# One context square per pair behind the roundings, one mix of each pair on VectorE, first mixes in two halves

**Trace summary.** The page is one execution under the profiler, slowest core; times in us unless marked ns, Lnnn a source line. Parts: engine busy times, 40 slices in busy tenths (PEclk is TensorE's granted clock), DMA queues, the critical chain, the costliest instruction groups (busy, mean ns, idle before and its releaser), DMA issues.

```text
span 110.5 us, 1927 instructions
## 1 busy us (share of the span) xinstructions
PE 103.3 (93%) x659; PEld 82.3 (74%) x659; DVE 78.7 (71%) x162; ACT 71.3 (64%) x115; POOL 56.1 (51%) x102
## 2 busy tenths in 40 slices
PE   6999999998799999989969999998999999999990
PEld 6988777855468459439848998656689999999870
DVE  0267967747959859968994342583989998888871
ACT  5243775793379587856995618968488766777500
POOL 7823598888888898899489387302100000000000
PEclk9999999999999999999999999999999999999999
DMA  3999999699700983693000000000299200000002
GB/s 90 250 292 269 411 415 389 191 393 392 276 9 0 298 296 154 180 419 153 0 0 0 6 0 0 0 0 12 85 341 384 109 0 0 0 0 0 0 6 83
DMA packets 4573, 16.31 MB, mean 148 GB/s; under 512 B 605, under 2 KB 1515, under 8 KB 4307
## 3 DMA queue, kind: packets, MB, share of 16 engines
q1 hardware_dynamic: 4419, 15.95, 40.9%
q10 hardware_dynamic: 144, 0.23, 0.7%
HBM read 15.93 MB, written 0.25 MB: 146 GB/s over the span
## 4 chain that ended last, share of the span: by engine, by line
PE 65%; DVE 17%; ACT 9%; issue 5%; ACTq 0%; DVEq 0%
PE ring L878 6%; PE ring L880 6%; PE ring L879 6%; PE ring L745 5%; PE misc_ps L616 4%; PE score_ps L700 4%; ACT square_junk L994 4%; PE score_ps L896 4%; PE attn_ps L769 4%; PE ring L671 3%; PE score_ps L908 3%; PE score_ps L912 3%; PE score_ps L909 3%; DVE probs L1257 3%; PE ring L672 3%
## 5 line engine op out<-in xcount | busy, mean ns | idle before, releaser
L1128 ACT ACTIVATE keyproj<-ring 128x896 f32<-128x896 f32 x16 | 14.7, 920 | 8.6 <-PE ring L880 8.5
L769 PEld LDWEIGHTS attn_ps<-wkq_space,mixT 128*112 128x112 f32 x128 | 14.2, 177 | 2.6 <-issue 2.6
L769 PE MATMUL attn_ps<-wkq_space,mixT 128*112 128x128 f32 x128 | 15.2, 276 | 0.1
L878 PE MATMUL ring<-hT_hi,w_hi 128*128 128x448 f32 (+2 forms) x36 | 14.1, 392 | 0.2
L879 PE MATMUL ring<-hT_lo,w_hi 128*128 128x448 f32 (+2 forms) x36 | 12.6, 349 | 0.0
L880 PE MATMUL ring<-hT_hi,w_lo 128*128 128x448 f32 (+2 forms) x36 | 12.6, 349 | 0.0
L538 POOL TENSOR_TENSOR w_lo<-w_full,w_hi 128x256 fp32r<-128x256 f32 x16 | 11.7, 730 | 1.3
L1476 DVE TENSOR_TENSOR keyproj<-keyproj,ctx_space 128x896 f32<-128x896 f32 x11 | 11.9, 1085 | 0.0
L994 ACT ACTIVATE square_junk<-ctx_space 128x1500 bf16<-128x1500 f32 x8 | 11.6, 1448 | 0.3
L986 ACT ACTIVATE mixT<-ring 128x448 f32<-128x448 f32 x15 | 7.1, 549 | 4.8 <-PE ring L745 4.7
L1236 DVE TENSOR_REDUCE row_max<-score_ps 128x8 f32<-128x448 f32 x8 | 5.0, 621 | 5.8 <-PE score_ps L700 5.8
(11 more groups left out here) (191 smaller groups left out, 253.1 us busy)
## 6 DMA issues: line engine op xcount, KB each, us to landing
ctx_space<-in_ctx_dram SPq DMA_DIRECT2D x4, 1500.0 KB, 6.6
ctx_space<-gates_dram SPq DMA_DIRECT2D x1, 1568.0 KB, 8.8
wvo<-in_w_dram SPq DMA_DIRECT2D x3, 512.0 KB, 4.7
wvo<-in_wvo_dram SPq DMA_DIRECT2D x1, 1024.0 KB, 9.4
ctx_head<-in_w_dram SPq DMA_DIRECT2D x2, 512.0 KB, 5.0
wkq_space<-in_wkq_dram SPq DMA_DIRECT2D x2, 256.0 KB, 4.4
wkq_space<-in_wkq_dram SPq DMA_DIRECT2D x1, 512.0 KB, 6.1
mixT<-in_w_dram SPq DMA_DIRECT2D x1, 512.0 KB, 11.2
```

The lines of the kernel that those rows point to most:

```text
L769: last = nc.tensor.matmul(attn_ps[0:ROWS, 0:D], mixT[:, s, :], M[:, s, :], start=(s == 0), stop=(s == HEADS - 1))
L878: nc.tensor.matmul(sums, hi, hT_hi[:, cols], start=True, stop=False)
L1128: nc.scalar.activation(hidden(e), ring[:, 2 * (e % 2):2 * (e % 2) + 2, 0:TOKENS], ACT.Silu).then_inc(S["hidden_ready"], 1)
```

**Old kernel.**

| | value |
|---|---|
| time, median of 3 | 113.18 us (113.02 to 116.33) |
| profiled execution, own time | 112.47 us |
| its span | 110.5 us |
| PE busy | 103.3 us, 93% |
| DVE busy | 78.7 us, 71% |
| ACT busy | 71.3 us, 64% |
| POOL busy | 56.1 us, 51% |
| context squares, L994 on 128x1500 | 8, mean 1448 ns |
| TensorE's granted clock | full speed in all 40 slices |
| PE share of the chain that ended last | 65% |

**Reference program.**

```python
x = x + tanh(g_xattn[0]) * xattn(layernorm(x), ctx, ctx, w_q, w_k, w_v, w_o)
#   scores = q k^T * HEAD_DIM**-0.5 + causal mask (-10000); softmax; weights @ v; @ w_o
x = x + tanh(g_ffn[0]) * ffn(layernorm(x))
#   softmax router over 14 experts, the best 2 kept, 2 shared experts,
#   each silu(rmsnorm(x) * rw @ W1) @ W2
```

**Modification.** The squares of the context are spread: one behind the two roundings of each pair, one behind its exponentials (before, two behind the exponentials and the last one behind the last roundings). The transfer of the second context pair is issued right behind the first. VectorE copies mix C0.1.1, C1.1.1, C2.1.1 and, as before, C3.0.1; ScalarE takes M3, ahead of the first roundings, and VectorE copies M2 earlier. In the first and the last pair the mixes of the first batch run in two halves of the head chunks. The filler products behind the second transposes of the first pair and behind the last transposes are dropped.

```diff
--- before.py
+++ after.py
@@ -80,7 +80,6 @@
 RING_BANKS = 4
 WARM_PRODUCTS = 38
 SPLIT_PRODUCTS = 4
-LAST_PRODUCTS = 6
 FIRST_PRODUCTS = 6
 FOLD_PRODUCTS = 10
 
@@ -102,10 +101,11 @@
 
 
 
-DVE_MIX = f"C{PAIRS - 1}.0.1"
+
+DVE_MIXES = [f"C{t}.1.1" for t in range(PAIRS - 1)] + [f"C{PAIRS - 1}.0.1"]
 SPLIT_JOBS = [j for j in RING_JOBS if j[0] in "AP"]
-ACT_JOBS = [j for j in RING_JOBS if j in SPLIT_JOBS or (j[0] == "C" and j != DVE_MIX)
-            or j in ("K15", "M0", "M1") or (j[0] == "K" and int(j[1:]) % 2 == 0)]
+ACT_JOBS = [j for j in RING_JOBS if j in SPLIT_JOBS or (j[0] == "C" and j not in DVE_MIXES)
+            or j in ("K15", "M0", "M1", "M3") or (j[0] == "K" and int(j[1:]) % 2 == 0)]
 DVE_JOBS = [j for j in RING_JOBS if j in SPLIT_JOBS or j not in ACT_JOBS]
 STACK = SLOT + Q
 
@@ -445,12 +445,12 @@
 
             first_four(0)
             context(0)
+            context(1)
             sp.wait_ge(S["ctx_lo_ready"], 1)
             first_four(1)
             sp.wait_ge(S["w1_scaled_ready"], SHARED)
             sp.dma_start(stage_pair[:, :], A["w1"][:, 6 - SHARED:8 - SHARED, :].rearrange("p e f -> p (e f)"))\
                 .then_inc(S["w1_pair_loaded"], 16)
-            context(1)
             sp.dma_start(w2_whole[:, 0:SHARED, :, :], A["w2_shared"]).then_inc(S["w2_shared_loaded"], 16)
             for n in (2, 3):
                 sp.dma_start(w2_whole[:, n, :, :], A["w2"][:, WHOLE[n] - SHARED, :, :])\
@@ -725,28 +725,32 @@
                             ring[:, bank_of(job), i * P:(i + 1) * P],
                             probs[:, t % 2, h:h + 2, :].rearrange("p h s -> p (h s)"), ident[:, :])
                     last.then_inc(S["ring_filled"], 1)
-                    if t == 0:
+                    if t == 0 and half == 0:
                         keep_warm(FIRST_PRODUCTS, attn_ps[:, 0:P])
 
-            def mix_context(t, bb):
-                cols = slice(bb * Q, (bb + 1) * Q)
-                for n, (weights, moving) in enumerate(((ctx_hi, probs_hi), (ctx_lo, probs_hi),
-                                                       (ctx_hi, probs_lo))):
-                    for half in range(2):
-                        if bb == 0 and n == 0:
-                            pe.wait_ge(S["act_drained"], ACT_JOBS.index(f"P{t}.{half}") + 1)
-                        if bb == 0 and n == 2:
-                            pe.wait_ge(S["dve_drained"], DVE_JOBS.index(f"P{t}.{half}") + 1)
-                    for odd in range(2):
-                        job = f"C{t}.{bb}.{odd}"
-                        if n == 0:
-                            wait_bank_free(pe, job)
-                        rows = slice(odd * SLOT, odd * SLOT + Q)
-                        last = nc.tensor.matmul(ring[:, bank_of(job), 0:8 * Q],
-                                                weights[rows, 2 * t + bb, :], moving[rows, :, cols],
-                                                start=(n == 0), stop=(n == 2))
-                        if n == 2:
-                            last.then_inc(S["ring_filled"], 1)
+            def mix_context(t, bb, halves):
+
+                batch = slice(bb * Q, (bb + 1) * Q)
+                for part in halves:
+                    chunks = slice(4 * part[0], 4 * part[-1] + 4)
+                    for n, (weights, moving) in enumerate(((ctx_hi, probs_hi), (ctx_lo, probs_hi),
+                                                           (ctx_hi, probs_lo))):
+                        for half in part:
+                            if bb == 0 and n == 0:
+                                pe.wait_ge(S["act_drained"], ACT_JOBS.index(f"P{t}.{half}") + 1)
+                            if bb == 0 and n == 2:
+                                pe.wait_ge(S["dve_drained"], DVE_JOBS.index(f"P{t}.{half}") + 1)
+                        for odd in range(2):
+                            job = f"C{t}.{bb}.{odd}"
+                            if n == 0:
+                                wait_bank_free(pe, job)
+                            rows = slice(odd * SLOT, odd * SLOT + Q)
+                            sums = bank(job, 8 * Q)[:, 4 * Q * part[0]:4 * Q * (part[-1] + 1)]
+                            last = nc.tensor.matmul(sums, weights[rows, 2 * t + bb, :],
+                                                    moving[rows, chunks, batch],
+                                                    start=(n == 0), stop=(n == 2))
+                            if n == 2 and part is halves[-1]:
+                                last.then_inc(S["ring_filled"], 1)
 
             def transpose_guard():
                 pe.wait_ge(S["guard_max_ready"], 1)
@@ -788,15 +792,13 @@
 
             for t in range(PAIRS):
                 transpose_probs(t)
-                if t == PAIRS - 1:
-                    pe.wait_ge(S["shifted_ready"], 2 * PAIRS)
-                    keep_warm(LAST_PRODUCTS, score_ps[:, 0, 0:P])
                 if t == 0:
                     pe.wait_ge(S["ctx_lo_ready"], 1)
                 if 0 < t < PAIRS - 1:
                     scores(t + 1, 0)
-                for bb in range(2):
-                    mix_context(t, bb)
+
+                mix_context(t, 0, [[0], [1]] if t in (0, PAIRS - 1) else [[0, 1]])
+                mix_context(t, 1, [[0, 1]])
                 if t + 1 < PAIRS:
                     scores(t + 1, 1)
                 if t < PAIRS - 1:
@@ -1036,19 +1038,20 @@
             nc.scalar.activation(tanh_col[:, :], gate_col[:, :], ACT.Tanh).then_inc(S["tanh_ready"], 1)
             context_squares([0])
             softmax_exp(0, 1)
+            evacuate_own(["M3"])
 
             for t in range(PAIRS):
                 evacuate_own([f"P{t}.{half}" for half in range(2)])
+                context_squares([2 * t + 1])
                 if t == 0:
 
                     act.wait_ge(S["w1_scaled_ready"], 6)
-                if t == PAIRS - 1:
-                    context_squares([7])
                 evacuate_own([f"C{t}.{bb}.{odd}" for bb in range(2) for odd in range(2)])
                 for half in range(2):
                     if t + 1 < PAIRS:
                         softmax_exp(t + 1, half)
-                context_squares([[1, 2], [3, 4], [5, 6], []][t])
+                if t + 1 < PAIRS:
+                    context_squares([2 * t + 2])
 
             def round_rows(part, filled, ready):
 
@@ -1297,13 +1300,16 @@
             evacuate_own(["K11", "K13"])
             softmax_normalise(0, [0])
             softmax_shift(0, [1])
+            evacuate_own(["M2"])
             softmax_normalise(0, [1])
-            evacuate_own(["M2", "M3"])
             dve.wait_ge(S["tanh_ready"], 1)
             for t in range(PAIRS):
                 evacuate_own([f"P{t}.{half}" for half in range(2)])
                 if t + 1 < PAIRS:
                     softmax_shift(t + 1, [0])
+                    if t == 0:
+                        dve.wait_ge(S["w1_scaled_ready"], 6)
+                    evacuate_own([f"C{t}.1.1"])
                     softmax_shift(t + 1, [1])
                     softmax_normalise(t + 1, [0])
                     softmax_normalise(t + 1, [1])
@@ -1311,7 +1317,7 @@
                     dve.wait_ge(S["h_scale_ready"], t)
                     normalised(t - 1).then_inc(S["h_ready"], 1)
                 if t == PAIRS - 1:
-                    evacuate_own([DVE_MIX])
+                    evacuate_own([DVE_MIXES[t]])
                     dve.wait_ge(S["squares_done"], GROUPS + B)
                     nc.vector.tensor_reduce(guard_max[:, 0:1], guard_parts[:, 0:GROUPS], AX.X, ALU.max)
                     nc.vector.tensor_reduce(guard_max[:, 1:2], guard_parts[:, GROUPS:GROUPS + B],
```

**Predicted.** A loop through VectorE, TensorE and ScalarE was taken to bound the kernel around the change, TensorE being 93% busy. Gains of 0.35, 0.1 and 0.2 us, sum 0.65 us off 113.18, gave 112.5 us, range 111.6 to 113.4.

**After the run.** The edit saved 1.0% of the run time.

| | before | after |
|---|---|---|
| time, median | 113.18 us | 111.93 us |
| ratio to before | | 0.990, 95% interval 0.988 to 0.993 |
| profiled execution, own time | 112.47 us | 113.97 us |
| its span | 110.5 us | 111.9 us |

The kernel became 1.1 us faster (0.0098 of 113.18), inside the forecast range and by more than the 0.65 us of the sum. The profiled execution of the kernel after is a disturbed one: TensorE's clock was granted at about half (the 1.2 GHz level) in the fourth of the 40 slices, 8.4 to 11.2 us, after slices in which TensorE was busy to 60, 90 and 70%; the four other executions of that kernel record a mean granted clock of 1.000 and spans of 109.4 to 109.9 us.

What follows compares the result with a forecast made beforehand.

Steps and rivals of the forecast that it cites:

- the sum: Whole kernel: net 0.35 us in the first pair, 0.1 us in second and third, 0.2 us in the last; 0.65 us.
- First pair: Attention's first pair: second remainder directly behind its rounding and narrower products, less a later attention_out; net gain 0.35 us.
- the 0.53 us of the forecast: First pair: second remainder ends earlier, 0.4 us; two of the eight products behind it half as wide, 0.13 us.
- The 0.2 us set against it: First pair: square before the mixes' copies; three copies end near 31.3, attention_out may start 0.2 us later than it could.
- Second pair: Second attention pair: ScalarE rounds about a microsecond sooner, but roundings barely held TensorE; net 0.1 us together with the third.
- TensorE reached the last products 0.12 us after its own earlier ones: Second and third pair: TensorE's gap before the last products is 0.12 us, so earlier roundings gain little; net 0.1 us.
- Third pair: Third attention pair, forecast with the second: earlier roundings, VectorE's new 0.6 us copy falls into idle time; net 0.1 us.
- Last pair: Last attention pair: remainders run without a gap behind VectorE's own residual; split mixes and dropped filler give 0.2 us.
- The later stages, bound by TensorE, should pass it on: Stages behind the attention pairs: the 0.65 us gained should reach the end, giving 112.5 us.
- The strongest way to a slower kernel: Three pairs: square fills ScalarE's idle time; copies, next exponential and attention_out 0.3 us late in each; with lost gains 114.1 us.

**Why the direction was right and the gain larger than the sum.**

The kernel took 0.990 of its time before (0.988 to 0.993), 1.1 us less; the forecast was 112.5 us in 111.6 to 113.4, from a sum of 0.65 us. The main cause is that in all four attention pairs the softmax remainders, and with them the products that need them, come sooner: the pairs became 1.63 us shorter, and later stages gave 0.53 us back. Of the 1.63 us, split by which kernels show each step, the squares' new place has the largest share, 0.66 us (0.40, 0.13 and 0.13 us in the second, third and last pair). The half mixes with the dropped fillers have 0.37 us, the copies 0.32 us, and 0.29 us came from VectorE no longer meeting a GpSimd instruction. The timings alone do not show this order: on the kernel before, the squares alone gave a ratio of 0.995 (0.992 to 0.998), the redistributed copies alone 0.996 (0.994 to 0.999), the half mixes alone 0.998 (not told from 1). Their 0.6, 0.4 and 0.2 us come near the whole, but the meeting's 0.29 us is in the first and again in the second, so they do not simply add. With the squares' old order put back into the changed kernel the ratio was 0.9935, and the stretch from the second `fold_values` (TensorE's products ahead of the first pair) to the end 0.50 us longer.

The total inside the range owes something to luck: the gain in the pairs was forecast 1.0 us too small and the loss behind them not at all. Had all 1.63 us arrived, the kernel would have taken 111.55 us, below the range.

- **First pair, forecast net 0.35 us, measured 0.50 us.** The second remainder follows its rounding at once, and the products behind it start 0.40 us sooner and take 0.99 us instead of 1.09 us: 0.50 us for the 0.53 us of the forecast. The 0.2 us set against it, for copies that wait behind the square, did not come: the three copies ended 7.59 us behind the start of the second `fold_values`, earlier than the 7.9 us forecast. Copies alone gave 0.32 us here, halves alone 0.19 us.
- **Second pair, forecast 0.1 us together with the third, measured 0.40 us. This step failed: "TensorE reached the last products 0.12 us after its own earlier ones", "so the roundings barely held it".** The gap of 0.12 us was taken for the whole price of the wait. The remainders waited 0.29 us for the first rounding. With the squares respread that rounding ends 0.76 us sooner (forecast: about a microsecond), the remainders begin 0.38 us sooner, and the twelve products take 1.48 us in one run instead of 0.67 + 0.12 + 1.08 = 1.87 us. The squares alone did the same (1.49 us), and with their old order put back the two runs returned. The gap is 0.12 us of the difference; the other 0.27 us is what it costs to end one run and begin another. The Trainium skill, in TensorE: Matmul & The Clock Gate, sections Single matmul latency and Back-to-back issue gap, gives a lone warm bf16 product a constant of 398 cycles on top of its columns, of which almost nothing is left between products that follow one another; by that figure one break costs about 0.17 us, an estimate. The traces agree for `attention_out`, where one break costs 0.18 us (1.97 + 1.97 us for 3.76 us), and are above it here, with 0.27 us for products that run two at a time on two row groups.
- **Third pair, in the same 0.1 us, measured 0.42 us.** About 0.29 us of it is luck: the forecast held nothing of the kind. VectorE's normalisation of 112 rows took 0.76 us in the kernel before, because it met a GpSimd subtraction (44.74 to 45.47 us) and ended 0.09 us behind it. That subtraction starts 21.3 to 21.4 us behind the second `fold_values` in each kernel that does not hold it back. The normalisation started 21.4 us behind it in the kernel before, and 20.5 us in the kernel after, where it was over before the subtraction began and took 0.34 us. Holding that one GpSimd instruction back in the kernel before brought the normalisation to 0.34 us and the step from 9.35 to 9.07 us. Moving the copies alone did the same, since its first pair is 0.32 us shorter; moving the halves alone did not bring it early enough, and it took 0.91 us in a step of 9.50 us. The remaining 0.13 us came only where the squares were respread: without the meeting, and with the squares in the old order, the remainders wait for the rounding and begin 0.19 us behind the start of VectorE's instruction ahead of them; with the new order they begin 0.07 us behind it.
- **Last pair, forecast 0.2 us, measured 0.31 us.** The remainders do run without a gap behind VectorE's own work, as forecast. Halves alone gave 0.18 us here and left squares ahead of the rounding in the chain; the squares alone gave nothing; together they gave 0.31 us. Splitting the mixes and dropping the filler were not tried apart.
- **"The later stages, bound by TensorE, should pass it on": this step failed too, by 0.5 us.** Of 1.63 us only 1.10 us arrived. The guard's product of two single numbers met GpSimd for 0.65 us instead of 0.37 us, which held the second part of `attention_out` for 0.32 us. With GpSimd kept idle there the product took 0.15 us, `attention_out` 3.76 us instead of 4.26 us, and the kernel came to a ratio of 0.985 (0.980 to 0.991). The other 0.21 us went in the expert stage.
- The strongest way to a slower kernel, copies and exponentials late by 0.3 us in each pair, did not occur: VectorE's idle time before the row maxima took the new copy (0.57 us were left of 1.28 us), and ScalarE's idle time took the square.

The meetings themselves are what the Trainium skill describes in SBUF — State Buffer, section Who interferes with whom: VectorE and GpSimd share one pair of ports, over which an instruction of VectorE with two inputs in SBUF contends with one of GpSimd that reads SBUF, and which an instruction of VectorE in a two-port mode takes whole; the one issued later blocks until the first has finished. The traces agree for the product: it ended at 59.42 us beside a GpSimd subtraction that ended at 59.41 us in the kernel before, both at 60.44 us in the kernel after, and within 0.01 us of one in the other five kernels where GpSimd was at work. For the normalisation they show the ends alone, 0.09 us apart in the 0.76 us and the 0.91 us cases; which mode it runs in was not recorded.

Two things stay open. The expert stage takes 44.00 us instead of 43.79 us, the products of its first weights 351 ns instead of 349 ns; it is so in all three kernels with the respread squares (43.99 to 44.00 us) and in none of the others (43.76 to 43.79 us). The kernel with the squares' old order put back keeps the early transfer of the second context pair and has 43.77 us, so it is not that transfer alone; the reason was not found. And whether the new order of the squares needs the earlier transfer was not tried; the transfer without the new order left the step to the third pair at 9.07 us.

**What to carry to other kernels.**

A wait in the middle of a run of matmuls costs more than the idle time that it shows: compare the whole run, broken and unbroken, before calling a link slack. Where VectorE and GpSimd both work from SBUF, a change of 0.3 us can make or end a meeting of the two, so look whether the end of a slow VectorE instruction falls on that of a GpSimd one before giving its time to the change, and keep GpSimd idle around short instructions that the critical path waits for.

**What the runs showed of the hardware.**

A VectorE product of one element by one took 0.15 us undisturbed and 0.35 to 0.66 us with GpSimd at work (0.35, 0.37, 0.49, 0.49, 0.54, 0.65, 0.66 us in seven kernels); in each of the seven it ended within 0.01 us of a GpSimd subtraction of 128x256. A row normalisation of 112x128 took 0.34 us with GpSimd idle, and 0.76 and 0.91 us where it ended 0.09 us behind such a subtraction. Sixteen plus sixteen products of `attention_out` took 3.76 us in one run and 1.97 + 1.97 us in two, even before any wait between them is counted. Twelve products of 56 rows and 448 columns, two at a time, took 1.48 us in one run and 0.67 + 1.08 us in two.
